# A mixture-of-experts kernel: bias row moved from TensorE to ScalarE and VectorE, one tile fewer, more buffers, pad work moved

**Profiler page.** One profiled execution on the slowest core, in us unless ns is written; L12 is line 12 of the kernel. 1 busy time (PEld: TensorE's weight loads), 2 busy tenths in 40 slices (PEclk: granted clock), 3 DMA queues, 4 the chain that ended last, 5 costly groups with the idle time before them and its releaser, 6 DMA issues.

```text
span 338.9 us, 9709 instructions
## 1 busy us (share of the span) xinstructions
PE 278.4 (82%) x2964; PEld 236.9 (70%) x2964; DVE 271.8 (80%) x944; ACT 194.7 (57%) x580; POOL 202.7 (60%) x235
## 2 busy tenths in 40 slices
PE   2599999999999997431499999999999999999100
PEld 1357766667677764330498999999999999999100
DVE  7458999999999998762177888888887988888184
ACT  2447888888888764351255565665656556565000
POOL 6877787556555655685045666666577656666300
PEclk9999999999999997555599999999999999999755
DMA  3666766655411121126213322232232322221299
GB/s 89 243 219 193 261 235 191 189 174 182 172 54 53 57 72 56 49 71 275 71 41 90 93 81 63 59 88 86 80 88 63 92 86 75 76 48 26 54 387 302
DMA packets 33953, 41.39 MB, mean 122 GB/s; under 512 B 6609, under 2 KB 27586, under 8 KB 32240
## 3 DMA queue, kind: packets, MB, share of 16 engines
q10 hardware_dynamic: 5424, 16.00, 13.8%
q1 hardware_dynamic: 22160, 12.00, 13.6%
q0 software_dynamic: 6320, 12.78, 11.0%
HBM read 25.89 MB, written 14.84 MB: 120 GB/s over the span
## 4 chain that ended last, share of the span: by engine, by line
PE 45%; DVE 30%; issue 10%; DMA 6%; POOL 5%; ACT 1%; ACTq 0%; SPq 0%; POOLq 0%; DVEq 0%
PE sc_all L1341 10%; PE sc_all L1345 10%; PE bank L1355 10%; POOL expert_rows L507 4%; DVE sm L864 4%; DVE st L821 3%; PE bank L1325 3%; DVE qk L835 2%; DVE aog L884 2%; DMA expert_rows<-rr,pad_rows 2%; DMA wgu_sb<-expert_rows 2%; PE sc_all L1153 2%; PE bank L1176 2%; DVE h L899 1%; PE bank L1201 1%
## 5 line engine op out<-in xcount | busy, mean ns | idle before, releaser
L507 POOL DMA_INDIRECT expert_rows<-rr,pad_rows x96 | 96.7, 1007 | 62.2 <-issue 44.3
L462 POOL DMA_INDIRECT dispatched_rows<-rr,slot x64 | 63.6, 994 | 41.3 <-DVE slot L970 25.3
L1101 DVE SCALAR_TENSOR_TENSOR pad_rows<-sc_all,wcur,pad_rows 128x128 f32<-128x128 f32 x192 | 58.6, 346 | 32.5 <-PE sc_all L1345 25.4
L698 ACT ACTIVATE pad_rows<-sc_all,wcur 128x128 f32<-128x128 f32 x192 | 59.9, 363 | 17.9 <-PE sc_all L1341 17.8
L1341 PE MATMUL sc_all<-pad_rows,wcur 128*128 128x128 f32 x384 | 59.6, 279 | 0.0
L1345 PE MATMUL sc_all<-pad_rows,wcur 128*128 128x128 f32 x384 | 59.5, 278 | 0.0
L1355 PE MATMUL bank<-wd_sb,pad_rows 128*128 x384 | 59.1, 277 | 0.2 <-DVE pad_rows L1101 0.2
L692 ACT ACTIVATE pad_rows<-bank 128x128 f32<-128x128 f32 x96 | 26.6, 277 | 55.5 <-PE bank L1325 55.5
L1341 PEld LDWEIGHTS sc_all<-pad_rows,wcur 128*128 128x128 f32 x384 | 52.2, 197 | 0.0
L1345 PEld LDWEIGHTS sc_all<-pad_rows,wcur 128*128 128x128 f32 x384 | 51.5, 195 | 0.0
L1355 PEld LDWEIGHTS bank<-wd_sb,pad_rows 128*128 128x128 f32 x384 | 51.0, 193 | 0.4 <-issue 0.4
(11 more groups left out here) (187 smaller groups left out, 502.0 us busy)
## 6 DMA issues: line engine op xcount, KB each, us to landing
wgu_sb<-wgu ACTq DMA_DIRECT2D x8, 1032.0 KB
pad_rows<-dispatched_rows SPq DMA_DIRECT2D x96, 65.0 KB, 1.8
wd_sb<-wd ACTq DMA_DIRECT2D x4, 1024.0 KB
rr<-rr SPq DMA_DIRECT2D x16, 128.0 KB, 2.6
wgu_sb<-expert_rows SPq DMA_DIRECT2D x8, 256.0 KB, 6.7
wgu_sb<-expert_rows ACTq DMA_DIRECT2D x8, 256.0 KB, 7.4
expert_rows<-rr,pad_rows POOLq DMA_INDIRECT x96
dispatched_rows<-rr,slot POOLq DMA_INDIRECT x64, 2.7
```

Source lines behind the costliest of these rows:

```text
L462: pool.indirect_dma_start(xs_dram, bass.IndirectOffsetOnAxis(ap=slot[:, u % BUFS, k, s:s + 1], axis=0), rr[:, u % BUFS, k, s, :], None).th ...
L507: pool.indirect_dma_start(y_dram, bass.IndirectOffsetOnAxis(ap=xs[:, r, D + 1:D + 2].bitcast(U32), axis=0), ysb[:, r, :], None, bounds_che ...
L698: nc.scalar.activation(sg[:, r % 2, q * P:(q + 1) * P], g_ps[r % 2][:, q * P:(q + 1) * P], ACT.Silu, bias=wcur[:, r % 2, 2 * FF + q:2 * FF ...
L1101: V.scalar_tensor_tensor(out=hh[:, r, q * P:(q + 1) * P], in0=u_ps[r][:, q * P:(q + 1) * P], scalar=wcur[:, r, 2 * FF + 2 + q:2 * FF + 3 + ...
```

**Starting point.**

| | before |
|---|---|
| time, median of 3 runs | 339.73 us (338.83 to 341.96) |
| profiled execution: time, span | 340.64 us, 338.9 us |
| PE, PEld busy share of the span | 82%, 70% |
| DVE, ACT, POOL busy share | 80%, 57%, 60% |

**Task.**

```python
probs = jax.nn.softmax(x @ Wgate + bgate, axis=-1)
router_w, sel = jax.lax.top_k(probs, 2)
comb = (jax.nn.one_hot(sel, 32, dtype=x.dtype) * router_w[..., None]).sum(axis=1)
def body(acc, xs):
    Wg_e, bg_e, Wu_e, bu_e, Wd_e, bd_e, w_e = xs
    h = jax.nn.silu(x @ Wg_e + bg_e) * (x @ Wu_e + bu_e)
    acc = acc + w_e[:, None] * (h @ Wd_e + bd_e)
    return (acc, None)
```

**Change tried.** The bias no longer enters by a matmul: its operands (the selector, and the bias in three bfloat16 pieces) go, and so do the operations that make them. Instead all 32 bias rows are loaded to every partition, ScalarE evicts the down product times the row weight, and VectorE adds bias times row weight to it in place. There are 95 tiles instead of 96, 12 row places instead of 8, four transposed tiles, and three weight buffers, filled a tile further ahead. The pad tables are made in pipeline step 2 instead of 17, the pads are scattered ahead of the last unit's four scatters instead of after the first of them, and token numbers are written two units ahead.

```diff
-TILES = TOP * TOK // P + E
+TILES = TOP * TOK // P + E - 1
...
+WB = 3
...
-        wcur = sb("wcur", [P, 2, WE])
+        wcur = sb("wcur", [P, WB, WE])
...
-        R = 8
+        R = 12
+        XT = 4
...
             def scatter(u):
 
+                if u == UNITS - 1:
+                    expert_pads()
...
-                        if u == UNITS - 1 and k == 0 and s == 0:
-                            expert_pads()
...
             token_ids(0)
+            token_ids(1)
             for u in range(UNITS):
-                if u + 1 < UNITS:
-                    token_ids(u + 1)
+                if u + 2 < UNITS:
+                    token_ids(u + 2)
                 scatter(u)
...
             for j in range(TILES):
                 r = j % R
-                pool.wait_ge(y_ready[r], j // R + 1)
+                pool.wait_ge(y_ready, j + 1)
...
+                elif t < 14:
+                    n = E * D // 2
+                    c = t - 12
+                    act.dma_start(bd_sb[:, c * n:(c + 1) * n],
+                                  bd[c * n:(c + 1) * n].rearrange("(a n) -> a n", a=1).broadcast_to([P, n])).then_inc(bd_in, 16)
...
-            act.wait_ge(pool_const, CONST_POOL)
-            nc.scalar.activation(sel[:], selp[:, :, None].broadcast_to([P, E, P]), ACT.Copy).then_inc(sel_ready, 1)
...
+            def scale_y(j):
+                r = j % R
+                act.wait_ge(y_made, j + 1)
+                if j >= R:
+                    act.wait_ge(y_out[r], j // R * 16)
+                nc.scalar.activation(ysb[:, r, :], y_ps[j % 2], ACT.Copy, scale=xs[:, r, D:D + 1]).then_inc(y_scaled, 1)
 
             evac_xT(0)
-            for j in range(TILES):
+            for j in range(TILES + 1):
                 if j + 1 < TILES:
                     evac_xT(j + 1)
-                silu(j)
+                if j < TILES:
+                    silu(j)
+                if j >= 1:
+                    scale_y(j - 1)
...
-                if t == UNITS + 1:
+                if t == 2:
                     pad_tables()
-                if t == UNITS + 2:
-                    expert_bias()
...
             def copy_weights(j, e):
-                if j >= 2:
-                    dve.wait_ge(hh_ready, 2 * j - 2)
-                V.tensor_copy(wcur[:, j % 2, :], wgu_sb[:, bass.ds(e * WE, WE)]).then_inc(w_copied, 1)
+                if j >= WB:
+                    dve.wait_ge(hh_ready, 2 * (j - WB) + 2)
+                V.tensor_copy(wcur[:, j % WB, :], wgu_sb[:, bass.ds(e * WE, WE)]).then_inc(w_copied, 1)
...
-            def evac_y(j):
+            def add_bias(j, e):
                 r = j % R
-                dve.wait_ge(y_made, j + 1)
-                V.tensor_scalar(ysb[:, r, :], y_ps[r % 2], xs[:, r, D:D + 1], None, ALU.mult).then_inc(y_ready[r], 1)
+                dve.wait_ge(y_scaled, j + 1)
+                V.scalar_tensor_tensor(out=ysb[:, r, :], in0=bd_sb[:, bass.ds(e * D, D)], scalar=xs[:, r, D:D + 1],
+                                       in1=ysb[:, r, :], op0=ALU.mult, op1=ALU.add).then_inc(y_ready, 1)
...
-            for j in range(TILES + 2):
-                if j < TILES:
-                    copy_weights(j, e)
+            copy_weights(0, e[0])
+            e.append(expert_of(1))
+            for j in range(TILES + 3):
                 if j + 1 < TILES:
-                    e = expert_of(j + 1)
+                    copy_weights(j + 1, e[j + 1])
+                if j + 2 < TILES:
+                    e.append(expert_of(j + 2))
                 if 0 <= j - 1 < TILES:
                     gate(j - 1)
-                if 0 <= j - 2 < TILES:
-                    evac_y(j - 2)
+                if 0 <= j - 3 < TILES:
+                    add_bias(j - 3, e[j - 3])
...
             def down(j, e):
                 r = j % 2
                 if j >= 2:
-                    pe.wait_ge(y_ready[(j - 2) % R], (j - 2) // R + 1)
+                    pe.wait_ge(y_scaled, j - 1)
                 for q in range(2):
                     pe.wait_ge(hh_ready, 2 * j + (q + 1))
-                    M(y_ps[r], hh[:, r, q * P:(q + 1) * P], wd_sb[:, bass.ds(e * (2 * D) + q * D, D)],
-                      start=(q == 0), stop=False)
-                M(y_ps[r], sel[:, bass.ds(e, 1), :].rearrange("p a t -> p (a t)"), bd_bf[:],
-                  start=False, stop=True).then_inc(y_made, 1)
+                    ins = M(y_ps[r], hh[:, r, q * P:(q + 1) * P], wd_sb[:, bass.ds(e * (2 * D) + q * D, D)],
+                            start=(q == 0), stop=(q == 1))
+                ins.then_inc(y_made, 1)
```

More of the change, by code:

```diff
@@ L49, with build @@
 LAST = 7
-def build(nc, ids, wt, rows, decay, biases, wqkv, wout_t, wgate, wgu, wd, ebias, out):
+def build(nc, ids, wt, rows, decay, biases, wqkv, wout_t, wgate, wgu, wd, bd, out):
     ctx = ExitStack()
@@ L103, in build @@
         pad_rows = sb("pad_rows", [P, PADS, ROW])
[L104 to L108, removed]
+        bd_sb = sb("bd_sb", [P, E * D])
         eps_ln = sb("eps_ln", [P, 1])
@@ L181, in build @@
         xs = in_pads(R, ROW)
-        xT = in_pads(R, P)
+        xT = in_pads(XT, P)
         sg = in_pads(2, FF)
@@ L219, in build @@
         rows_in = sem("rows_in")
-        ebias_in = sem("ebias_in")
+        bd_in = sem("bd_in")
         wout_in = sem("wout_in")
@@ L242, in build @@
         routing_ready = sem("routing_ready")
-        expert_bias_ready = sem("expert_bias_ready")
-        sel_ready = sem("sel_ready")
         emb_in = [sem(f"emb_in{b}") for b in range(GATHERS)]
@@ L315, in build @@
         y_made = sem("y_made")
-        y_ready = [sem(f"y_ready{r}") for r in range(R)]
+        y_scaled = sem("y_scaled")
+        y_ready = sem("y_ready")
         y_out = [sem(f"y_out{r}") for r in range(R)]
@@ L322, in build @@
         TAB_STEPS = 14
-        CONST_IDENT = 8
+        CONST_IDENT = 7
         CONST_MASKS = CONST_IDENT + 2
-        CONST_POOL = CONST_MASKS + 10
+        CONST_POOL = CONST_MASKS + 7
         y_t = y_dram.rearrange("(k p t) d -> p k t d", k=TOP, p=P)
@@ L330, in build, with uses @@
         block = ctx.enter_context(nc.Block())
[L332 to L338, removed]
+        def uses(r):
+            return (TILES - 1 - r) // R + 1
         def seqs(u):
@@ L354, in _ @@
             sp.dma_start(wgate_sb[:], wgate).then_inc(wgate_in, 16)
-            for c in range(3):
-                sp.dma_start(bd_in[32 * c:32 * c + 32, :], ebias).then_inc(ebias_in, 16)
             for u in range(UNITS):
@@ L388, in _ @@
             for r in range(R):
-                sp.wait_ge(y_out[r], 16 * (TILES // R))
+                sp.wait_ge(y_out[r], 16 * uses(r))
             sp.wait_ge(gu_made, TILES)
@@ L413, in _ @@
             made(pool.memset(tri[:], 1.0))
-            made(pool.memset(selp[:], 0.0))
             made(pool.iota(par_i[:], [[0, 1]], base=0, channel_multiplier=1))
@@ L485, in _ @@
             gather(4)
[L486 to L489, removed]
             assert n[0] == CONST_POOL
@@ L492, in _ @@
                 gather(u)
+            pool.wait_ge(pool_const, CONST_POOL)
             token_ids(0)
+            token_ids(1)
             for u in range(UNITS):
-                if u + 1 < UNITS:
-                    token_ids(u + 1)
+                if u + 2 < UNITS:
+                    token_ids(u + 2)
                 scatter(u)
@@ L680, in _ @@
                     zero_pads(t - 6)
-            act.wait_ge(pool_const, CONST_POOL)
-            nc.scalar.activation(sel[:], selp[:, :, None].broadcast_to([P, E, P]), ACT.Copy).then_inc(sel_ready, 1)
             nc.scalar.preload_act_table(ACT.Silu)
             def evac_xT(j):
-                r = j % R
                 act.wait_ge(xT_made, j + 1)
-                if j >= R:
-                    act.wait_ge(gu_made, j - (R - 1))
-                nc.scalar.activation(xT[:, r, :], xT_ps[r % 2], ACT.Copy).then_inc(xT_ready, 1)
+                if j >= XT:
+                    act.wait_ge(gu_made, j - (XT - 1))
+                nc.scalar.activation(xT[:, j % XT, :], xT_ps[j % 2], ACT.Copy).then_inc(xT_ready, 1)
             def silu(j):
-                r = j % R
+                r = j % 2
                 act.wait_ge(g_made, j + 1)
                 for q in range(2):
-                    nc.scalar.activation(sg[:, r % 2, q * P:(q + 1) * P], g_ps[r % 2][:, q * P:(q + 1) * P], ACT.Silu,
-                                         bias=wcur[:, r % 2, 2 * FF + q:2 * FF + q + 1]).then_inc(sg_ready, 1)
+                    nc.scalar.activation(sg[:, r, q * P:(q + 1) * P], g_ps[r][:, q * P:(q + 1) * P], ACT.Silu,
+                                         bias=wcur[:, j % WB, 2 * FF + q:2 * FF + q + 1]).then_inc(sg_ready, 1)
+            def scale_y(j):
[4 more added lines that the diff above has]
+                nc.scalar.activation(ysb[:, r, :], y_ps[j % 2], ACT.Copy, scale=xs[:, r, D:D + 1]).then_inc(y_scaled, 1)
             evac_xT(0)
-            for j in range(TILES):
+            for j in range(TILES + 1):
```

(44 more changed lines are left out.)

**Effect.** Run time went down by 3.2%.

The kernel after the change takes 328.79 us (median of 4 runs, 326.67 to 330.0) against 339.28 us in the runs beside it (4 runs, 336.7 to 341.96). The ratio is 0.968, 95% interval 0.964 to 0.972: 10.5 us less, faster. The profiled execution after is the quickest of its four (326.67 us, span 324.9 us), and that of before lies above its median (340.64 us, span 338.9 us). The two traces therefore differ by 14.0 us, 3.5 us more than the medians. They say where the time went, and the medians how much it is.

What follows compares the result with a forecast made beforehand. The prediction took TensorE's gapless work in the expert loop to bound the kernel. Savings of 5.4 + 1.5 + 2.5 + 1.0 - 0.4 = 10.0 us gave 330 us, between 326 and 335.

Steps and rivals of the forecast that it cites:

- the tile that went: Expert loop: one tile fewer, counted as 1.5 us less.
- VectorE's two setup blocks: Ahead of the loop: pad tables and bias pieces delay slots scatters wait for; 2.5 of 3.3 us counted as saved.
- The loop's term: Expert loop: TensorE keeps the pace, a tile falls from 1.51 to about 1.45 us; 95 times 0.057 is 5.4 us.
- the room that was claimed: Expert loop: ScalarE at 1.2 us and VectorE near 1.28 us a tile both fit under TensorE's 1.45 us.
- The new eviction on ScalarE: Expert loop: ScalarE takes over the eviction from PSUM, some 0.28 us a tile.
- The row places: Row places no longer stall TensorE; about 1 us saved, counted together with pads that land earlier.
- The strongest way to the other side: Expert loop: longer chain holds a tile at 1.60 us, time 344 us; chance of slower by over 1% 0.04.
- The pads: Ahead of the loop: pads land earlier; about 1 us saved, counted together with the row places.
- the lengthening of the end by the ScalarE hop: Very end of the kernel: the added ScalarE step costs about 0.4 us.

**Why the prediction was right, and which of its steps were off.**

**The main cause.** The kernel became faster by 10.5 us (339.28 to 328.79 us, ratio 0.968, interval 0.964 to 0.972) mainly because TensorE, which works through the expert loop without a gap, does less per tile: 1.45 us instead of 1.51 us once the bias matmul is gone. Putting a matmul of that size back into the changed kernel brought the tile back to 1.51 us and the time to 332.9 us, 4.1 us more; leaving the bias matmul out of the kernel before, with nothing else changed (so that the bias is not added), took 6.1 us off (338.86 to 332.78 us). The rest has smaller parts: 1.5 us for the tile that went, and 2.6 us by the medians for VectorE's two setup blocks, below. With the 4.1 us that is 8.2 of the 10.5 us; no run assigns the other 2.3 us.

**The loop's term was sized well.** The prediction put the matmul at 95 x 0.057 = 5.4 us, between those two measurements, and 1.5 us on the tile that went. The second was not run by itself; a tile of 1.45 us in the trace is its price. What the prediction did not have is a further 2.6 us that the traced loop lost (146.3 to 136.6 us in all), mostly in its first tiles, where the granted clock reached 1.00 at 4 us instead of 6 us after the first transposition. With 12 row places alone in the kernel before, the traced loop was 2.5 us shorter too, while the medians fell by only 0.6 us. So how much of it belongs to the change is open.

**ScalarE and VectorE had the room that was claimed.** They were to stay under 1.45 us a tile at 1.2 and 1.28 us; in the trace they are busy for 1.16 and 1.30 us. VectorE's addition was taken to be of the size of its old eviction, and it is: 0.343 us against 0.342 us. The new eviction on ScalarE, put at 0.28 us, takes 0.368 us, because it carries the row weight as a per-row scale; without one the eviction of an equal tile takes 0.269 us. The Trainium skill, page "ScalarE: Activation LUTs", section "What ACT_TABLE_LOAD costs", gives about 93 ns for each such pointer operand; the trace agrees with 368 - 269 = 99 ns.

**The row places were mis-sized in kind.** The prediction had them as a part of 1 us, for loads that TensorE no longer waits for. By the times they are no gain of their own: 12 places in the kernel before brought 338.3 us against 338.86 us, ratio 0.9956 with an interval (0.9901 to 1.0011) that includes 1. They are what the rest of the change needs. With 8 places the changed kernel took 347.25 us, 18.5 us more and slower than before, at 1.69 us a tile. The strongest way to the other side that the prediction named was that the longer chain from TensorE over ScalarE and VectorE to the scatter, with VectorE's reads of expert numbers in it, holds a tile at 1.60 us. In that form it did not come: with 12 places the tile is 1.45 us and VectorE is busy for 1.30 us of it. But the longer chain keeps each place out longer, and with 8 places that sets the pace; the prediction did not join the two. One turn of a place, from the trace: 7.25 us from transposition to scatter (the fourth tile from the end is transposed 3 x 1.45 us ahead of the last at 295.95 us, and scattered at 298.85 us; 5.9 us before), 2.3 us until the scatter lands, 0.15 us until the next load is issued and 1.9 us for it, 11.6 us in all. Over 8 places that is 1.45 us a tile, the whole tile and no slack; over 12 it is 0.97 us. With the shorter turn of before, 10.2 us, 8 places carried a tile of 1.475 us in the kernel before without the bias matmul.

The landing of the scatter is the largest part of that turn after the way to the scatter. The Trainium skill, page "DMA: Bandwidth & Descriptors", section "Anatomy of one DMA — SWDGE (gpsimd) path", puts such a transfer at about 2.0 us plus the bytes over 436 GB/s; for the 64 KB of a tile that is an estimate of 2.15 us, and the trace, with a median of 2.3 us, agrees.

**VectorE's blocks ahead of the loop.** The pad tables (1.6 us) and the splitting of the bias (1.7 us) stood on VectorE ahead of the slot numbers that the scatters wait for, and the prediction counted 2.5 of these 3.3 us. Put back into the changed kernel they cost 2.6 us by the medians (331.39 us), with an interval that overlaps the changed kernel's, and in the trace they start the last scatter 4.8 us later (158.2 instead of 153.4 us), as it was in the kernel before. Over all traces, four with the blocks and four without, the last scatter is 3.7 us later with them. So they were on the path; the traces make the term larger than forecast, and the medians agree with it as it stood. The pad tables at their new place, 17.86 to 19.42 us, delayed nothing that shows: the first product of scores and mask came at 20.13 us instead of 21.12 us.

**The pads.** Together with the places they were counted as about 1 us. Scattered after the first of the last unit's four scatters again, as before, they left the time where it was (328.11 us), though in the trace the way from the last scatter to the transposition that it releases is 0.9 us longer (7.83 instead of 6.93 us). That part is seen in the trace and not in the time.

**The end.** The step that was too small is the lengthening of the end by the ScalarE hop, put at 0.4 us: from the last transposition to the end the trace before has 338.9 - 311.3 = 27.6 us, the one after 324.9 - 296.0 = 28.9 us, so 1.3 us. What the prediction left out is that VectorE now adds the bias a tile later: in its program the addition of a tile stands behind the product of the tile two further on. No run tested this by itself. The timeline of GpSimd at the end of the loop after the change (start us, us, operation, idle before and its releaser):

```profile
297.40 0.98 POOL L495 DMA_INDIRECT expert_rows<-rr,pad_rows  x1 [0.47 <-issue]
298.85 0.98 POOL L495 DMA_INDIRECT expert_rows<-rr,pad_rows  x1 [0.47 <-issue]
300.19 0.98 POOL L495 DMA_INDIRECT expert_rows<-rr,pad_rows  x1 [0.36 <-DVE rr L1093]
301.47 0.98 POOL L495 DMA_INDIRECT expert_rows<-rr,pad_rows  x1 [0.30 <-issue]
302.76 0.98 POOL L495 DMA_INDIRECT expert_rows<-rr,pad_rows  x1 [0.31 <-issue]
```

The fourth from the end still keeps the loop's distance of 1.45 us; the last two wait only for GpSimd itself, 1.28 us apart. The last starts 302.76 - 295.95 = 6.8 us after the last transposition, where before it was 316.90 - 311.26 = 5.6 us. That difference of 1.2 us is nearly all of the 1.3 us.

**What stays open.** The forecast of 330 us was 1.2 us off, partly by luck: terms that were too small on both sides, the setup blocks and the first tiles on one and the end on the other, cancelled in part. Only one execution after the change was traced, the quickest, 2 us below the median; in which stage the other executions lose those 2 us is not known. TensorE's mean granted clock points to one part: it was 0.924 in the quickest and 0.920 to 0.922 in the other three, and in the twenty runs of the kernel before that were timed beside the experiments it was 0.924 to 0.926 at 336.0 to 337.2 us, 0.921 at 337.9 us and 0.911 to 0.917 at 338.4 to 341.9 us.

**What to carry to other kernels.**

Where one engine works without a gap, a block taken from it shortens every turn of the loop (here 0.06 us a tile, taken away or put back), but the work must go somewhere, and a hop more makes each buffer stay out longer. Divide the full turn of a buffer (load, use, result, store, landing) by the number of buffers: if that is not clearly under the new pace, the hop eats the gain and more. Look as well at small blocks of setup that stand in front of a result which another engine waits for; here 3.3 us of them delayed the last scatter by 3.7 us on average.

**What the runs showed of the hardware.**

The small blocks on VectorE also cost TensorE its clock early: between 128 and 132 us the granted clock was 0.59 to 0.81 in all four traces that have the blocks, with 37 to 50 matmuls, and 1.00 in all four without them, with 63 to 67 matmuls. Afterwards, from 140 to 148 us, while TensorE works with gaps, all eight show 0.50, that is 1.2 GHz. That the lower clock added to the delay of the last scatter is not shown: it started at 156.6 to 156.7 us in the two traces with the lowest clock (0.59 and 0.67) and at 158.0 to 158.2 us in the two with 0.77 and 0.81.

A loop without slack in its buffers loses more than its average says. In the changed kernel with 8 row places instead of 12 the undisturbed turn of 11.6 us just fits 8 x 1.45 us, yet the loop ran at 1.69 us a tile. The loads there have a median of 1.9 us and reach 3.7 us, and once a turn, ten times in the trace, TensorE stood for a load, for a step of 2.4 to 3.1 us; in eight of the ten the load took 3.2 us or more. With 12 places loads of up to 3.0 us, between 200 and 290 us, stopped nothing.
